# Attention probabilities laid out as four blocks of 128 columns and one block of the rests, on one NeuronCore

## What was changed

The layout of `prob[u]` becomes four blocks of 128 columns, one for each group, and behind them one block of 128 that holds the four rests of 26, each padded to 32. The fifth tile is then a whole transpose like the other four. Subtraction and exponential each go over the four main blocks in one operation and over the rests in a second. Only the second of each pair raises the semaphore.

```diff
-PW = KC - P + (-(KC - P)) % 32 + P
+REST_W = 32
...
-        prob = [sb(f"prob{u}", [P, ROW_TILES, PW]) for u in range(4)]
+        prob = [sb(f"prob{u}", [P, PT * P]) for u in range(4)]
...
+        def prob_main(u):
+
+            return prob[u][:, 0:ROW_TILES * P].rearrange("p (g c) -> p g c", g=ROW_TILES)
+
+        def prob_rest(u):
+
+            return prob[u][:, ROW_TILES * P:].rearrange("p (g c) -> p g c", g=ROW_TILES)
...
                     for i, j in enumerate(tiles):
-                        if j < ROW_TILES:
-                            last = nc.tensor.transpose(bank_p[grp][:, i * P:(i + 1) * P], prob[u][:, j, 0:P], ident[:])
-                        else:
-                            for hg in range(ROW_TILES):
-                                last = nc.tensor.matmul(bank_p[grp][hg * PAIR:(hg + 1) * PAIR, i * P:(i + 1) * P], prob[u][:, hg, P:PW], ident[:],
-                                                        start=True, stop=True)
+                        last = nc.tensor.transpose(bank_p[grp][:, i * P:(i + 1) * P], prob[u][:, j * P:(j + 1) * P], ident[:])
                     last.then_inc(pt_psum, 1)
...
-                pv = prob[u][:, :, 0:KC]
-                nc.scalar.activation(pv, pv, ACT.Exp).then_inc(exp_done, 1)
+                main, rest = prob[u][:, 0:ROW_TILES * P], prob_rest(u)[:, :, 0:KC - P]
+                nc.scalar.activation(main, main, ACT.Exp)
+                nc.scalar.activation(rest, rest, ACT.Exp).then_inc(exp_done, 1)
...
-                nc.vector.tensor_tensor(prob[u][:, :, 0:KC].rearrange("p g (n h) -> p g n h", h=HG),
-                                        score_tiles(u).rearrange("p g (n h) -> p g n h", h=HG),
-                                        of.unsqueeze(2).to_broadcast([P, ROW_TILES, KV, HG]), ALU.subtract).then_inc(sub_done, 1)
+                for to, at in ((prob_main(u), 0), (prob_rest(u)[:, :, 0:KC - P], P)):
+                    last = nc.vector.tensor_tensor(to.rearrange("p g (n h) -> p g n h", h=HG),
+                                                   score_tiles(u)[:, :, at:at + to.shape[-1]].rearrange("p g (n h) -> p g n h", h=HG),
+                                                   of.unsqueeze(2).to_broadcast([P, ROW_TILES, to.shape[-1] // HG, HG]), ALU.subtract)
+                last.then_inc(sub_done, 1)
...
-                for p in prob:
-                    nc.vector.memset(p[:, :, KC:], 0.0)
+                for u in range(4):
+                    nc.vector.memset(prob_rest(u)[:, :, KC - P:], 0.0)
```

## What the kernel has to compute

```python
q = (layernorm(x) @ Wq.T).reshape(B, 256, 16, 16)
k, v = (ctx @ Wk.T, ctx @ Wv.T)                      # 77 rows, 16 heads of 16
att = softmax(einsum("bxhd,byhd->bhxy", q, k) * 16 ** -0.5, axis=-1)
x = x + tanh(g) * (einsum("bhxy,byhd->bxhd", att, v).reshape(B, 256, 256) @ Wout.T + bout)
```

## The kernel as it stood

| what | us |
|---|---|
| median of 3 runs | 875.76 |
| the profiled execution, its own time | 875.43 |
| its span, first to last instruction | 873.6 |
| TensorE busy (matmul) | 845.8 (97%) |
| VectorE busy | 534.7 (61%) |
| ScalarE busy | 447.5 (51%) |
| GpSimd busy | 277.0 (32%) |
| mean granted TensorE clock | 0.984 |

### Its profile

How to read it: one execution, slowest core, us unless ns; L and a number is a source line. 1 busy time by engine, 2 the same in 40 slices (tenths; PEclk the granted TensorE clock), 3 DMA queues, 4 the chain that set the end, 5 groups by cost and what they waited for, 6 DMA issues and landing times.

```text
span 873.6 us, 17749 instructions
## 1 busy us (share of the span) xinstructions
PE 845.8 (97%) x6052; PEld 726.7 (83%) x6052; DVE 534.7 (61%) x1107; ACT 447.5 (51%) x969; POOL 277.0 (32%) x329
## 2 busy tenths in 40 slices
PE   8899989999989999979999999999999999999997
PEld 6566657999956777658888999989999999989986
DVE  5687754556677877466446574646557473755658
ACT  4677756777746777432324462616345361625331
POOL 5243424787753452144451002020100102020130
PEclk9999999999969999979999999999999999999999
DMA  6323273776610000300113323413233231413252
GB/s 205 103 80 128 90 276 121 247 230 212 191 40 10 7 6 6 99 1 25 68 43 99 107 75 89 124 40 112 79 96 87 66 108 53 132 35 104 63 189 100
DMA packets 72648, 86.20 MB, mean 99 GB/s; under 512 B 29226, under 2 KB 45292, under 8 KB 72470
## 3 DMA queue, kind: packets, MB, share of 16 engines
q1 hardware_dynamic: 65382, 69.55, 26.4%
q10 hardware_dynamic: 3664, 9.46, 2.9%
q0 software_dynamic: 3552, 6.55, 2.2%
HBM read 63.28 MB, written 23.58 MB: 99 GB/s over the span
## 4 chain that ended last, share of the span: by engine, by line
PE 89%; ACT 3%; DVE 3%; POOL 2%; issue 1%; SPq 1%; DMA 1%; ACTq 1%; DVEq 0%; POOLq 0%
PE score L298 13%; PE score L299 13%; PE score L300 13%; PE bank_p L304 11%; PE bank_p L305 6%; PE bank_p L603 4%; PE bank L638 3%; PE bank L630 3%; PE bank_p L606 2%; PE score L591 2%; PE bank L620 2%; PE bank L552 2%; PE bank L616 2%; PE bank L623 2%; PE bank L617 2%
## 5 line engine op out<-in xcount | busy, mean ns | idle before, releaser
L1268 ACT ACTIVATE silu<-score 128x366 f32<-128x366 f32 (+1 forms) x144 | 72.5, 504 | 265.6 <-PE score L300 265.6
L304 PE MATMUL bank_p<-w_both,hid_hi 128*122 128x512 f32 (+1 forms) x432 | 152.7, 396 | 0.5 <-DVE hid_lo L1669 0.4
L1661 DVE TENSOR_TENSOR prod<-silu,score 128x366 f32<-128x366 f32 (+1 forms) x144 | 82.0, 569 | 113.4 <-ACT silu L1268 108.6
L298 PE MATMUL score<-xe_hi,w_both 128*128 128x366 f32 x448 | 147.5, 329 | 0.0
L299 PE MATMUL score<-xe_lo,w_both 128*128 128x366 f32 x448 | 147.4, 329 | 0.0
L300 PE MATMUL score<-xe_hi,w_both 128*128 128x366 f32 x448 | 147.2, 329 | 0.0
L2181 POOL DMA_INDIRECT slots_out<-yh,home_of x42 | 40.8, 972 | 331.4 <-DVE yh L1818 329.3
L305 PE MATMUL bank_p<-w_both,hid_lo 128*122 128x256 f32 (+1 forms) x432 | 121.0, 280 | 0.0
L304 PEld LDWEIGHTS bank_p<-w_both,hid_hi 128*122 128x122 f32 (+1 forms) x432 | 79.5, 184 | 21.4 <-DVE hid_lo L1669 1.1
L1997 POOL TENSOR_TENSOR w_both<-raw,w_both 128x512 fp32r<-128x512 f32 x62 | 82.6, 1364 | 31.7 <-ACT w_both L1051 25.0
L298 PE MATMUL score<-act_hi,w_both 128*128 (+2 forms) x256 | 88.2, 345 | 3.7 <-DVE prod L1661 3.7
(11 more groups left out here) (251 smaller groups left out, 1664.0 us busy)
## 6 DMA issues: line engine op xcount, KB each, us to landing
raw<-w_second_d SPq DMA_DIRECT2D x108, 256.0 KB, 2.7
raw<-w_first_d SPq DMA_DIRECT2D x56, 256.0 KB, 3.3
yh<-slot_rows SPq DMA_DIRECT2D x7, 674.6 KB
slot_rows<-yh ACTq DMA_DIRECT2D x5, 771.0 KB, 3.4
slots_out<-yh ACTq DMA_DIRECT2D x5, 512.0 KB, 4.5
slot_rows<-yh SPq DMA_DIRECT2D x3, 771.0 KB, 6.0
v_rest<-values SPq DMA_DIRECT2D x128, 1.6 KB
raw<-w_first_d ACTq DMA_DIRECT2D x8, 256.0 KB, 3.4
```

The source lines that it names most:

```text
L298: nc.tensor.matmul(o, a_hi, b_hi, start=start, stop=False)
L304: nc.tensor.matmul(o, a_hi, b.rearrange("p c d -> p (c d)"), start=start, stop=False)
L1268: nc.scalar.activation(silu[0:rows_n, buf, 0:width], src, ACT.Silu).then_inc(silu_done, 1)
L1661: nc.vector.tensor_tensor(prod[0:rows_n, buf, 0:width], silu[0:rows_n, buf, 0:width], up, ALU.mult).then_inc(gu_free, 1)
```

## Timing with the edit

New time over old: 0.9908, so faster.

The changed kernel has a median of 868.26 us (864.91 to 871.15, 7 runs), the kernel before in the same call 875.4 us (872.44 to 878.71, 7 runs). The ratio is 0.9908, 95% interval 0.9881 to 0.9934: 7.1 us less, where 13.7 were forecast. Faster by over 0.5% was right; the gain is a little over half of the forecast one, and the time stands 6.3 us above the 862.0 and 0.3 above the range's upper end of 868.

What follows compares the result with a forecast made beforehand. TensorE, busy all 13.70 us of a first-layer step, was taken as the bound until VectorE's and ScalarE's paths take over. First layer 6.0 plus second layer 7.7 gave 13.7 us gained: forecast 862.0, range 854 to 868.

Steps and rivals of the forecast that it cites:

- Rival 2: Short split operations cost a duration's whole fixed part (0.15 and 0.20 us), or another wait shows: 866 to 871, chance 0.1.
- another wait shows: In the attention steps, ScalarE finishing unit 2's copy before unit 3's transposes, or GpSimd's keys, would hold the step back.
- the loops as worked out: Main case: other engines' paths cap the attention steps' gain at 1.0 or 0.7 us; 859 to 866, chance 0.6.
- rival 1: TensorE decides everywhere, so the capped steps gain 1.67 us each: 5.5 us more gain, 856.5, chance 0.2.
- Rival 4: TensorE's clock falls in the steps because of new waits and more transposes: slower, 887 at one fall per step, chance 0.04.
- that releases the scores: First-layer step: VectorE's maximum and subtraction, ending at 87.92, let TensorE's scores start, with 0.72 us slack less 0.14.
- Loop A: First-layer step path through TensorE, ScalarE and VectorE back to the scores: 12.69 us after the change, gaining 1.0 a step.
- the steps that TensorE bounds: Steps without further rows' statistics, where TensorE decides again: 12.03 us first layer, 13.02 second, gaining 1.67 each.
- the ends of the layers: Last steps of each attention layer, counted as bounded by TensorE: 3.3 us gained in the second layer's two.
- the heads: First steps of both layers, where late-issued values limit the gain: 0.3 us kept in the first layer, 0.5 in the second.
- Loop C: SP's queue of 12 value DMAs a batch, one batch every 12.2 us; after 59.38 it falls back by nothing.

Runs made afterwards that it cites:

- the third experiment: Changed kernel with five whole transposes but subtraction and exponential unsplit, in a plain 616-column layout (computes something else): 866.12 us, ratio 0.9901.
- Residual first: Changed kernel with VectorE's statistics of the rows ahead moved behind the residual and unit 1's maximum and subtraction: 864.78 us; same edit in the kernel before: 874.26.
- the filler: 16 unused matmuls added before step 1's wait for values in each layer: changed kernel 867.58 us, with the residual first 865.39, kernel before 876.7.
- half of the loads: SP's 12 value DMAs a batch cut to 6 (output differs): kernel before 871.03 us, changed kernel 863.29, changed with the residual first 862.2.
- again: The changed kernel measured and profiled once more with no edit: 868.69 us, ratio 0.992.

## Afterwards

### Why the prediction was right, and where it fell short

**Right: the prices.** A unit's five transposes take 0.55 us, or 0.70 behind the scores, and the queries behind them 1.74 where the earlier trace rows had 1.92. The surplus of a second operation, start to start, from VectorE's and ScalarE's timelines of the same step:

```profile
79.26 0.86 DVE L1489 TENSOR_TENSOR prob<-score,mx 128x512 f32<-128x512 f32 x2
80.05 0.41 DVE L1497 TENSOR_TENSOR o_t<-bank,o_t 128x256 f32<-128x256 f32 x1
...
82.25 0.65 ACT L1103 ACTIVATE prob<-prob 128x512 f32<-128x512 f32 x1
...
82.95 0.64 ACT L1103 ACTIVATE prob<-prob 128x512 f32<-128x512 f32 x1
```

VectorE: 80.05 - 79.26 = 0.79 where one operation took 0.72 to 0.73: +0.07 (forecast 0.08). ScalarE: 0.70 where it was 0.61: +0.09 (forecast 0.1). The Trainium skill (VectorE: DVE Perf Modes, The TRN2 errata) gives fixed costs that I had turned into 0.125 and 0.19; the trace has about half of either between starts, and the measurement decides. Rival 2's dear operations are refuted by this and by the third experiment. Its other half, "another wait shows", is what happened, with other waits than the two that it named; the result lies in its range of 866 to 871 and above the 859 to 866 of the loops as worked out.

**Right: TensorE does not decide alone** (rival 1 out), and the experts keep their length. The second-layer steps come to 13.91 in the mean of three, forecast 14.00, but that is luck in part: the two with a wait for the residual took 14.12 and 14.20, the third 13.42. Rival 4 did not happen in the steps: with 20 transposes in each, their clock is 1.00, so the rule of the Trainium skill (TensorE: Matmul & The Clock Gate, Part 4) that such work does not count as busy did not matter here. Half clock stood in step 1 of each layer instead, and in the second layer it had stood in the kernel before too.

**Failed step 1: "that releases the scores".** Loop A was closed over unit 1's subtraction. VectorE's output in that order is residual, maximum, subtraction, and TensorE needs the residual first, for 2.12 us of weighted values ahead of the scores. From the residual's end (88.40) over 0.12 and 2.12 the scores start at 90.66; over the subtraction they could start at 90.09 + 0.14 = 90.23. The longer of two paths was left out, by 0.43; the first-layer steps took 13.06 and 13.12 where 12.69 was forecast. It was in the code (L698's wait) and not among the waits of before, where TensorE came later than the residual: that ended at 85.54 + 0.75 = 86.29, and the chain of before has

```profile
86.77 0.43 PE bank L616 x2
```

A satisfied wait leaves no idle row, but it has a slack, here 0.48 us, and the transposes alone save more than that in a step. "Residual first" takes the wait away and time with it, 3.9, 2.2 (with the filler) and 1.1 us (with half of the loads) in three pairs, and does nothing in the kernel before: shown, in sign; the size is not sharp, since the executions of each of these kernels lie 4 to 8 us apart. The waits of the trace, 3.4 us in all, agree.

**Failed step 2: the steps that TensorE bounds.** I priced the projection at 1.73 and the transposes ahead of it at 0.44 (0.59 before). The chain of such a step after:

```profile
97.67 0.44 PE bank L560 x4
98.10 0.03 issue
98.13 1.99 PE bank L633 x8
100.12 0.55 PE bank_p L610 x5
100.67 0.44 PE bank L560 x4
101.11 0.56 PE bank L619 x2
```

The 0.44 is the forecast one, but the projection takes 1.99 and the values' first pair 0.56 (0.43 elsewhere): 0.26 + 0.13 = 0.39 a step, so a step of 12.44 in place of 12.03, and 13.48 in place of 13.02. The weight loads suggest why (idle before them in brackets), after and before:

```profile
98.13 0.51 PEld L633 LDWEIGHTS bank<-wa,o_t 128*128 128x128 f32 x3 [0.26 <-DVE o_t L1497]
```

```profile
83.39 0.95 PEld L630 LDWEIGHTS bank<-wa,o_t 128*128 128x128 f32 x5
```

Before, the projection's first weight load started at 83.39, 0.27 ahead of the projection's start in the chain (83.66), beside the transposes. After, it and the first matmul both start at 98.13, since `o_t` (L1497) ends at 98.07. TensorE is so early that an operand is only just ready, and the load that used to hide stands bare. The Trainium skill (TensorE: Matmul & The Clock Gate, Part 2) says that the engine pulls weight loads ahead of matmuls under way; the row of before agrees with it, and in the row after, behind the wait, nothing is pulled ahead. The projection takes 1.99 to 2.01 in the chain of before as well, in two places where it stands behind a wait for `o_t` (42.28 and 136.31). How much of the 0.26 is the load itself is not separated: start to start the projection takes 1.83 (98.13 to 99.96) against 1.73 (83.50 to 85.23), and the rest is its later start. With some four such steps this is an estimate of 1.6 us. In the kernels with the residual first the steps without statistics take 12.49 and 13.47, again 0.4 to 0.5 over the forecast, and the others mostly 12.6 and 13.4 to 13.7. This was read from traces; no run took the wait for `o_t` away.

**Failed step 3: the ends of the layers.** The sum counted the last steps as steps that TensorE bounds (3.3 for the second layer's two, 2.0 for the first layer's end). The second layer's two gave 0.9 and 0.4, the first layer's end 1.1. The kernel before did not take its 14.69 us in these two but 14.36 and 16.22, and after the change the chain leaves TensorE there: from 349.84 to 355.40 it runs over VectorE's maxima, subtractions and normalisations (as it does there in five other profiles of the new layout), where before it stood on TensorE up to 353.22; and in the first layer it goes to ScalarE and its DMA issues at 106.28, before only at 113.13. One issue on that way took 1.85 us (0.63 to 1.24 in other profiles of the changed layout, 0.68 before), which is chance again. No run tries these paths.

**Failed step 4: the heads.** Forecast 0.3 and 0.5, measured -3.1 and -1.3 between the two profiles. That the values' arrival keeps the gain was said ("issued only just before they are read"). That a stretch at half clock can stand there was not. What such a stretch costs is measured (1.64 and 2.1 us), but whether the change brings it is not shown: in the second layer half clock stood before too, and also with half of the loads, and in the first layer a wait of 1.83 us in step 1 left the clock at 1.00 in one profile. The first layer's -3.1 holds the one long issue. Loop C, which was to fall back by nothing, does bind here in most profiles of the new layout: five (again, five transposes without splits, residual first, and two with the filler) have one more wait for values of 0.8 to 1.6 us at batch 3, between 72 and 76 us. The halved loads say that by medians about 1 us of all this is owed to the change.

**What adds up.** On medians 13.7 - 7.1 = 6.6 us are missing. The order accounts for 1 to 4, the projections and first pairs of TensorE's steps for some 1.6 by the trace, the values' arrival for about 1. Profile against profile 9.5 are missing, 5.2 of them in the heads and 3.4 at the ends of the layers, part of both by chance. How the terms share the 6.6, and what the ends of the layers cost by medians, stays open: the kernels scatter by 3 to 9 us between executions, and every one of these terms is smaller. That the time came so near the range's end is no merit of the sum: its prices held, and several of its paths did not.

### What to carry to other kernels

When an engine gets faster, list every semaphore that it waits on in the code, not only those that show as idle time: the satisfied ones have a slack too, and the smallest closes the next loop. Price operations of an engine that becomes just-in-time at their length behind a wait, not at the length that they had with a lead. And after taking time from the engine that bounds, look at the order on the others: moving independent work behind what the fast engine waits for cost nothing, gave 1 to 4 us here, and nothing that could be told from no change in the kernel before.

### What the hardware showed that I had not expected

In the chain a projection of eight matmuls took 1.73 us with its first weight load ahead of it and 1.99 where load and matmul started together, a first pair of the values 0.43 and 0.56. A TensorE wait of 1.6 us in step 1 was followed by pieces at half clock in the changed kernel (granted 0.76), while the five transposes without splits, with a wait of 1.83 us in the same place, stayed at 1.00; the length of the wait alone does not tell the two apart. The issue of one DMA on ScalarE's queue took 2.02 us in one execution and 0.40 to 0.43 in three others. A matmul of 128 columns in fp32 (the filler) is two records 0.11 us apart, so 0.22 us.
